# Attention over paged keys: keys turned and split once in DRAM instead of per tile on TensorE

### Which function is being tuned?

```python
q = rope(rmsnorm(x @ Wq.T, q_norm_w)); k = rope(rmsnorm(x @ Wk.T, k_norm_w)); v = x @ Wv.T
kc = k_cache[block_table].reshape(bsz, 512, HK, D)      # 64 pages of 32 keys
vc = v_cache[block_table].reshape(bsz, 512, HK, D)
k_all = concatenate([kc, k], axis=1); v_all = concatenate([vc, v], axis=1)
scores = einsum('bqhd,bkhd->bhqk', q, k_all) * SCALE    # cached keys past cache_seqlens are masked
o = einsum('bhqk,bkhd->bqhd', softmax(scores), v_all)
x = x + o @ Wo.T
x = x + session_layer(x)                                # small, behind it
```

### Which lines change?

Keys come in already turned from the host's array (head dimension first, 8 pages to a chunk) and are split once per key-head pair into high and low parts in a DRAM tensor `kd`: nine chunks before the first tile, then one chunk every two tiles. Each page is one 64 KB block of 128 rows of 512 bytes. SyncE reads the page numbers of a sequence into registers and issues one transfer per page, 16 per sequence, 64 per tile, into `KK`, which has one buffer per sequence of a tile. GpSimd gathers values alone. The key transposes, their copy and their subtraction are gone; the scaling by 1/sum moves from ScalarE to VectorE; the last third of the queries is turned one slot later; queries turn in the PSUM bank that the keys had.

```diff
+        def load_k(e, p, t, b, lo, hi):
+            row = bass.at_runtime_partition(PAGE[0:1, lo:hi], t * BT + b)
+            _, ids = nc.values_load_multi_w_load_instructions(row, engines=(e.engine,), ...)
+            for i, page in enumerate(ids):
+                e.dma_start(KK[:, b, lo + i, :, :, :].rearrange("p h l k -> p (h l k)").bitcast(F32),
+                            kd[bass.ds(p * PAGES + page, 1)].rearrange("a d n -> d (a n)")).then_inc(d_k[b], 16)
+        def store_k(e, c, src):
+            e.dma_start(kd[bass.ds(c * CHUNK, CHUNK)].rearrange("g d n -> d g n"), ...).then_inc(d_kd, 16)
...
+            def keys(p, T, t, b, lo=0, hi=NPP):            # SyncE
+                if known(T) != 0:
+                    sp.wait_ge(t_s, done(T - 1, 2 * b + 1))
+                    sp.sem_inc(s_step, 1)
+                load_k(sp, p, t, b, lo, hi)
...
             # SyncE, a tile: load_tab, load_x, then
+                keys(p, T, t, 3)
+                # even tiles: KIN <- kT[c]; odd tiles: store_k(c, KOUT)
                     acc_out(p, T - 2, t - 2)
                     acc_in(p, t - 1)
+                    keys(p1, T + 1, t1, 0, 0, NPP // 2)
+                    keys(p1, T + 1, t1, 0, NPP // 2, NPP)
+                    keys(p1, T + 1, t1, 1)
+                    keys(p1, T + 1, t1, 2)
...
-                        out=KV[:, b, blk, :], out_offset=None, in_=kv,     # GpSimd, rows of 2 KB
+                        out=VV[:, b, blk, :], out_offset=None, in_=vc,     # rows of 1 KB
...
-                copy(PB[:, u % 2, :], PB[:, u % 2, :], scale=RS[:, u % UN:u % UN + 1]).then_inc(a_norm, 1)
+                nc.vector.tensor_scalar(PB[:, u % 2, :], PB[:, u % 2, :], RS[:, u:u + 1], None, ALU.mult).then_inc(v_norm, 1)
...
-        SLOTS = {"end": (1, 2, 4), "squares": (2, 3, 5), "normalise": (3, 4, 6), "turn": (5, 6, 7)}
+        SLOTS = {"end": (1, 2, 4), "squares": (2, 3, 5), "normalise": (3, 4, 6), "turn": (5, 6, 8)}
...
             def scores(T, u, par):
-                pe.wait_ge(v_ktl, done(T, u))
-                pe.wait_ge(g_new, done(T, u))
-                for i in range(2):
-                    last = product(pSC[:, i, :], [(qh, ql, KT[:, u % 2, 0, keys], KT[:, u % 2, 1, keys])], range(3), 3)
+                if hk == 0:
+                    pe.wait_ge(d_k[b], (T + 1) * (NPP * 16))
+                    pe.wait_ge(g_new, T * BT + (b + 1))
+                for lo, hi in ((0, EDGE), (EDGE, SLOTS_K)):       # 9 and 8 pages of 32 keys
+                    kh, kl = (KK[:, b, lo:hi, hk, i, :] for i in range(2))
+                    last = product(dst, [(qh, ql, kh, kl)], range(3), 3)
-            def kt(T, u):
-                    last = turn(pKT[:, k * P:(k + 1) * P], KV[:, b, k, hk * D:(hk + 1) * D], IDENT[:, :])
```

More of the change, by code:

```diff
@@ L43 @@
 WC = QC + KC + VC
-ROW = KC + VC
+SLOTS_K = NPP + 1
+CHUNK = 8
+CHUNKS = PAGES // CHUNK
+AHEAD = CHUNKS + 1
 UN = 2 * BT
@@ L67, with cond_resid_kernel @@
 C_ALL = C_PAIR + NP
-def cond_resid_kernel(nc, x, xT, wqkv, wo, norm_w, kv, table, lens, lens_b, sess_c, sess_b, chan, seq,
+def cond_resid_kernel(nc, x, xT, wqkv, wo, norm_w, kT, vc, pages, table, lens, lens_b, sess_c, sess_b, chan, seq,
                       w_sess, b_sess, w2, b2, cst, out):
@@ L84, in cond_resid_kernel @@
         XH, XL = sb("XH", [P, CH, P], F32R), sb("XL", [P, CH, P], F32R)
-        KV = sb("KV", [P, BT, BLK, ROW])
-        KT = sb("KT", [P, 2, 2, KEYS], F32R)
+        KK = sb("KK", [P, BT, SLOTS_K, 2, 2, S], F32R)
+        VV = sb("VV", [P, BT, BLK, VC])
+        KIN = sb("KIN", [P, CHUNK * 2 * S])
+        KOUT = sb("KOUT", [P, CHUNK, 2, 2, S], F32R)
+        PAGE = sb("PAGE", [B, NPP], I32)
         PB = sb("PB", [P, 2, KEYS])
@@ L126, in cond_resid_kernel @@
         FREQ = PTS[:, 1, 3, 0:HALF]
[L129 to L134, removed]
+        VF = VV[:, :, :, :].rearrange("p b k c -> p (b k c)")
+        X1 = VF[:, 0:2048].rearrange("p (i n) -> p i n", i=4)
+        XM = VF[:, 2048:3072].rearrange("p (i n) -> p i n", i=2)
+        Z = VF[:, 3072:4096].rearrange("p (i n) -> p i n", i=2)
+        Y = PB[:, :, :].rearrange("p i k -> p (i k)")[:, 0:1024].rearrange("p (i n) -> p i n", i=2)
+        HB = [a.rearrange("p (h n) -> p h n", h=2)
+              for a in (PTS[:, :, :, :].rearrange("p i k n -> p (i k n)"), PN[:, :, :].rearrange("p u n -> p (u n)"))]
         WS = QU[:, 0:1024].rearrange("p (t n) -> p t n", t=NT)
@@ L149, in cond_resid_kernel @@
         pS = bank("pS", [P, 1024])
-        pKT, pPT, pO, pPN = (bank(n, [P, 512]) for n in ("pKT", "pPT", "pO", "pPN"))
+        pQ, pPT, pO, pPN = (bank(n, [P, 512]) for n in ("pQ", "pPT", "pO", "pPN"))
         pF = [bank(f"pF{i}", [P, 512]) for i in range(2)]
         pH = [[pS[:, 0:HID], pS[:, HID:2 * HID]], [pPT[:, :], pO[:, :]]]
-        pY = [pKT, pPN]
-        SPLIT = KEYS // 2
-        pSC = pS[:, :].rearrange("p (i n) -> p i n", i=2)[:, :, 0:SPLIT]
+        pY = [pQ, pPN]
+        EDGE = 9
+        S_FROM = HID - EDGE * S
+        pSC = pS[:, S_FROM:S_FROM + KEYS]
         accd = nc.dram_tensor("accd", (NP + 1, NT, P, HID), F32, kind="Internal").ap()
         tabd = nc.dram_tensor("tabd", (NT, P, 4 * D), F32, kind="Internal").ap()
+        kd = nc.dram_tensor("kd", ((NP * CHUNKS + 2) * CHUNK, P, 4 * S), F32, kind="Internal").ap()
         d_idx, d_cst, d_small, d_x0, d_tab, d_xr, d_acc, d_out, d_wo = (
@@ L165, in cond_resid_kernel @@
         d_w = [sem(f"d_w{i}") for i in range(4)]
[L166 to L172, removed]
+        d_k = [sem(f"d_k{i}") for i in range(BT)]
+        d_v = [sem(f"d_v{i}") for i in range(BT)]
+        d_kin = [sem(f"d_kin{i}") for i in range(AHEAD)]
+        d_kd, d_page = sem("d_kd"), sem("d_page")
+        d_tabs = [sem(f"d_tabs{i}") for i in range(NT // 2)]
+        t_s, t_pt, t_pv, t_qkv, t_op, t_qt = (sem("t_" + n) for n in ("s", "pt", "pv", "qkv", "op", "qt"))
+        a_kh, a_pt, a_exp, a_oth, a_qkv, a_qth, a_xh, a_wh, a_woh, a_sin = (
+            sem("a_" + n) for n in ("kh", "pt", "exp", "oth", "qkv", "qth", "xh", "wh", "woh", "sin"))
+        v_kl, v_pn, v_max, v_norm, v_otl, v_rs, v_ss, v_var, v_qn, v_v = (
+            sem("v_" + n) for n in ("kl", "pn", "max", "norm", "otl", "rs", "ss", "var", "qn", "v"))
         v_qtl, v_xl, v_wl, v_wol, v_op, v_mask, v_idx, v_angle, v_tabs, v_own = (
             sem("v_" + n) for n in ("qtl", "xl", "wl", "wol", "op", "mask", "idx", "angle", "tabs", "own"))
-        g_rstd, g_u, g_rope, g_new = (sem("g_" + n) for n in ("rstd", "u", "rope", "new"))
+        g_rstd, g_u, g_rope, g_new, g_kl = (sem("g_" + n) for n in ("rstd", "u", "rope", "new", "kl"))
         v_step, g_step, s_step = (sem(n) for n in ("v_step", "g_step", "s_step"))
@@ L187, in pairs, with rest @@
         def pairs(e, tile, after):
-            def rest(p, T0, nxt):
+            def rest(p, T0, c0, nxt):
                 with e.Fori(0, (NT - 4) // 2) as i:
[L194 to L200, removed]
+                    tile(p, T0 + i * 2 + 2, i * 2 + 2, 0, 2, nxt, c0 + i + 1 if nxt else None)
+                    tile(p, T0 + i * 2 + 3, i * 2 + 3, 1, 2, nxt, c0 + i + 1 if nxt else None)
+                tile(p, T0 + NT - 2, NT - 2, 0, 1, nxt, c0 + NT // 2 - 1 if nxt else None)
+                tile(p, T0 + NT - 1, NT - 1, 1, 0, nxt, c0 + NT // 2 - 1 if nxt else None)
+            tile(0, 0, 0, 0, 2, True, AHEAD)
+            tile(0, 1, 1, 1, 2, True, AHEAD)
             with e.Fori(0, NP - 1) as p:
[L202 to L205, removed]
+                rest(p, p * NT, p * CHUNKS + AHEAD, True)
+                tile(p + 1, p * NT + NT, 0, 0, 2, True, p * CHUNKS + (AHEAD + CHUNKS))
+                tile(p + 1, p * NT + (NT + 1), 1, 1, 2, True, p * CHUNKS + (AHEAD + CHUNKS))
+            rest(NP - 1, (NP - 1) * NT, 0, False)
             after(NP * NT)
@@ L286, in load_w, with kin, kout, by_page @@
             e.dma_start(AREAS[AREA[k]], src).then_inc(d_w[AREA[k]], 16)
+        def load_k(e, p, t, b, lo, hi):
+            row = bass.at_runtime_partition(PAGE[0:1, lo:hi], t * BT + b)
+            _, ids = nc.values_load_multi_w_load_instructions(
+                row, engines=(e.engine,), min_val=0, max_val=PAGES - 1,
+                skip_runtime_bounds_check_because="the DMA itself checks its address against kd")
+            for i, page in enumerate(ids):
+                e.dma_start(KK[:, b, lo + i, :, :, :].rearrange("p h l k -> p (h l k)").bitcast(F32),
+                            kd[bass.ds(p * PAGES + page, 1)].rearrange("a d n -> d (a n)")).then_inc(d_k[b], 16)
+        def kin(c):
+            return KIN[:, :] if c == AHEAD - 1 else KIN0[:, c, :]
+        def kout(c):
+            if c == AHEAD - 1:
+                return KOUT[:, :, :, :, :]
+            n = CHUNK * 4 * S
+            return KOUT0[:, c * n:(c + 1) * n].rearrange("p (g h l k) -> p g h l k", g=CHUNK, h=2, l=2)
+        def by_page(a):
+            return a.rearrange("p (g h k) -> p g h k", g=CHUNK, h=2)
+        def store_k(e, c, src):
```

(190 more changed lines are left out.)

55 lines of the change are left out of this document (26 added, 29 removed).

### Where does the old version spend its time?

How to read it: one execution, slowest core, us unless ns; L and a number is a source line. 1 busy time by engine, 2 the same in 40 slices (tenths; PEclk the granted TensorE clock), 3 DMA queues, 4 the chain that set the end, 5 groups by cost and what they waited for, 6 DMA issues and landing times.

```text
span 2701.3 us, 56250 instructions
## 1 busy us (share of the span) xinstructions
PE 2526.1 (94%) x17409; PEld 2277.0 (84%) x17409; DVE 1875.8 (69%) x5799; ACT 1767.9 (65%) x3696; POOL 1861.8 (69%) x2325
## 2 busy tenths in 40 slices
PE   3899999999999999999898999999999999999998
PEld 3788888898888988898788988898888898888883
DVE  7667766766767766766766767766767766776756
ACT  3666666666666666666666666666667666666655
POOL 4667777776667767777766777777767776777760
PEclk7999999999999999999999999999999999999999
DMA  6554444445354444445444444444445445444443
GB/s 213 162 147 135 119 136 143 123 132 192 110 158 132 122 136 144 124 131 152 153 149 136 123 136 144 121 133 146 153 141 161 124 132 148 133 119 136 141 118 113
DMA packets 137646, 376.17 MB, mean 139 GB/s; under 512 B 24032, under 2 KB 24432, under 8 KB 137456
## 3 DMA queue, kind: packets, MB, share of 16 engines
q0 software_dynamic: 82464, 269.04, 34.7%
q1 hardware_dynamic: 53824, 103.25, 11.8%
q10 hardware_dynamic: 1232, 2.36, 0.3%
HBM read 349.39 MB, written 29.36 MB: 140 GB/s over the span
## 4 chain that ended last, share of the span: by engine, by line
PE 65%; DVE 12%; POOL 10%; issue 8%; ACT 2%; DMA 2%; DVEq 0%; POOLq 0%; SPq 0%; ACTq 0%
PE pF L1010 23%; PE pO L1106 13%; PE pS L1010 11%; PE pKT L1079 5%; PE pPT L1090 5%; POOL QU L491 4%; POOL KV L458 3%; PE pO L1107 3%; POOL QU L497 2%; DVE QU L783 2%; PE pF L1056 2%; DVE QU L793 2%; DVE KT L723 2%; PE pPN L1091 1%; DMA KV<-in_kv,IDXC 1%
## 5 line engine op out<-in xcount | busy, mean ns | idle before, releaser
L458 POOL DMA_INDIRECT KV<-in_kv,IDXC x1024 | 1063.0, 1038 | 523.4 <-PE pO L1107 232.4
L741 DVE CUSTOM_DVE_ANT_0 PB<-pS,MASK 128x544 f32<-128x544 f32 x512 | 370.6, 724 | 553.1 <-PE pS L1010 546.9
L551 ACT ACTIVATE KT<-pKT 128x512 fp32r<-128x512 f32 x512 | 306.4, 598 | 454.2 <-PE pKT L1079 453.8
L1106 PEld LDWEIGHTS pO<-PTS,KV 128*128 128x128 f32 x4096 | 522.7, 192 | 38.4 <-DVE OTL L723 12.3
L1106 PE MATMUL pO<-PTS,KV 128*128 128x128 f32 x4096 | 544.8, 276 | 6.7 <-DVE OTL L723 6.6
L551 ACT ACTIVATE PB<-PB,RS 128x544 f32<-128x544 f32 x512 | 382.8, 748 | 126.8 <-DVE RS L758 126.0
L1010 PE MATMUL pS<-KT,QTH 128*128 128x272 f32 x2048 | 450.4, 310 | 16.3 <-POOL KT L473 7.3
L572 ACT ACTIVATE PB<-PB,BIAS 128x544 f32<-128x544 f32 x512 | 384.7, 751 | 34.4 <-DVE BIAS L741 33.9
L723 DVE TENSOR_TENSOR KT<-pKT,KT 128x512 fp32r<-128x512 f32 x512 | 351.0, 686 | 12.4 <-ACT KT L551 10.4
L1010 PE MATMUL pF<-WH,XH 128*128 128x512 f32 x768 | 317.3, 413 | 28.2 <-DVE WL L723 17.5
L1010 PEld LDWEIGHTS pS<-KT,QTH 128*128 128x128 f32 x2048 | 318.2, 191 | 19.6 <-issue 19.3
(11 more groups left out here) (102 smaller groups left out, 4632.7 us busy)
## 6 DMA issues: line engine op xcount, KB each, us to landing
KV<-in_kv,IDXC POOLq DMA_INDIRECT x1024, 3.5
ACC<-accd SPq DMA_DIRECT2D x64, 256.0 KB
accd<-ACC SPq DMA_DIRECT2D x64, 256.0 KB, 3.5
XR<-in_xT SPq DMA_DIRECT2D x63, 256.0 KB
TAB<-tabd SPq DMA_DIRECT2D x63, 256.0 KB, 2.7
STAGE<-in_wo SPq DMA_DIRECT2D x16, 512.0 KB, 4.1
QU<-in_wqkv SPq DMA_DIRECT2D x13, 512.0 KB, 5.5
tabd<-KV SPq DMA_DIRECT2D x4, 1024.0 KB, 4.4
```

Source lines behind the costliest of these rows:

```text
L458: nc.gpsimd.indirect_dma_start(out=KV[:, b, blk, :], out_offset=None, in_=kv, in_offset=bass.IndirectOffsetOnAxis(ap=IDXC[:, par, n:n + 1] ...
L551: return nc.scalar.activation(dst, src, ACT.Copy, **kw)
L741: nc.vector.tensor_tensor_reduce(out=out, in0=pSC, in1=m, scale=-SCALE, scalar=3e38, op0=ALU.add, op1=ALU.min, accum_out=BIAS[:, u:u + 1]) ...
L1106: mm(pO[:, 0:P], KV[:, b, k, KC + hk * D:KC + (hk + 1) * D], PTS[:, u % 2, k, :], start=(k == 0), stop=False)
```

### What were the times without the change?

| | |
|---|---|
| device time, median of 3 runs | 2702.88 us (2701.43 to 2705.35) |
| the profiled execution, span | 2701.3 us |
| TensorE busy with matmuls | 2526.1 us, 94% of the span |
| VectorE, ScalarE, GpSimd busy | 69%, 65%, 69% |
| `KT<-pKT,KT` on VectorE (key subtraction) | x512, mean 686 ns |
| `KT<-pKT` on ScalarE (key copy) | x512, mean 598 ns |
| `PB<-PB,RS` on ScalarE (scaling) | x512, mean 748 ns |
| DMA | 376.17 MB, of it 269.04 MB gathered by GpSimd's queue |

### Did it help?

Slower: a run takes 17.2% more time than it did.

The kernel after the change takes 3166.64 us (3164.63 to 3168.37, 4 runs) against 2702.15 us before in the same runs: a ratio of 1.1716, 95% interval 1.17 to 1.1733. It is slower by 464 us. Slower was forecast too, but by only 77 us, at 2,780 us, and the measured time lies outside the forecast's range of 2,450 to 3,000 us.

What follows compares the result with a forecast made beforehand. SyncE's queue was taken as the limit, with TensorE waiting for keys: 41 us a tile times 64 is 2,624 us, plus 202 us of the rest less overlap, put at 2,800 us; predicted 2,780 us, range 2,450 to 3,000.

Steps and rivals of the forecast that it cites:

- SyncE's tile: SyncE's queue, in order: 64 page transfers, four old issues, accumulator wait and five page-number reads, 37 to 45 us a tile.
- an estimate of 0.42 to 0.54 us: SyncE's queue: estimated cost of each added page transfer; 64 cost 27 to 35 us a tile.
- the row of transfers that waited for nothing: Profile before: two transfers with computed addresses that wait for nothing start 0.54 us apart, 0.34 us of it the issue.
- The other issues: SyncE's queue: four old issues per tile besides the page transfers, put at 2 us.
- The wait for the accumulator: SyncE's queue: wait for the accumulator's store, 219.8 us over 64 tiles or 3.4 us each.
- the five reads of page numbers: SyncE's queue: five reads of page numbers into registers per tile, priced by no row, put at 1 us each.
- the 202 us of the rest: Kernel before outside its tiles: 2,703 - 64 x 39.08 = 202 us, less overlap that the chunk work also uses.
- The gain on TensorE: TensorE's path: key transposes removed, 512 units at 0.44 us, 225 us; a tile falls to about 35 us.
- the case that TensorE stays the limit: Steady tiles: SyncE fits in 35 us with about 0.4 us a page and short reads; kernel 2,470 us; faster 0.45.
- The small pieces: Key transfers: the keys' bytes double, in pieces of 512 bytes, which may add to SyncE's time; no size given.

### Why the prediction had the direction right and the size wrong

- **The main cause was named.** The forecast said that SyncE, with 64 more transfers per tile in one queue, becomes the limit and that TensorE waits for keys. With two pages per transfer, all bytes kept but lookups halved too, the kernel took 2514.92 us; with all transfers kept and an eighth of the bytes it took 3100.1 us, against 3166.64 us for the change as made; with all transfers, lookups and bytes kept and a quarter of the transfers issued by ScalarE it took 2730.01 us. The number of transfers and lookups that SyncE handles one after the other is what made the kernel slower by 464 us; its queue took 63% of the chain that ended last.
- **The direction was a narrow call.** The forecast gave slower 0.51 and faster 0.45: its 37 to 45 us for SyncE's tile (four sequences and one pair of key heads) lie on both sides of the 39.08 us that a tile took before.
- **The step that failed was SyncE's tile.** It was put at 37 to 45 us, with 41 us carried on. From the first to the last scores 64 tiles took 3081.6 - 64.4 = 3,017 us, 47.1 us each, where before they took 2619.2 - 52.3 = 2,567 us, 40.1 us each (matmuls of the scores, before and after: count, shortest, median and longest in ns, first and last start). Six us more than forecast in each of 64 tiles make up practically all of the 387 us between 2,780 us and the measured time.

```profile
L1010 PE MATMUL pS<-KT,QTH x2048: 282/290/575, 52.3 to 2619.2; 128*128 128x272 f32 x187
L1103 PE MATMUL pS<-KK,QTH x2048: 280/294/604, 64.4 to 3081.6; 128*128 128x256 f32 x94, 128*128 128x288 f32 x93
```

- **Three terms of that tile were too small.** In the steady stretch tiles of about 45 and 48 us take turns; the one taken apart here lasted 45.22 us. Its pages cost 0.525 us each, 33.6 us. The middle of an estimate of 0.42 to 0.54 us had given 31 us; the row of transfers that waited for nothing had said 0.54 us, and no row stood behind 0.42 us. The other issues, five with the one for the chunk of keys and not four, and the gaps around them took about 3.6 us, not 2 us. The third term was put at nothing: at the end of 22 of the 64 tiles, where a loop begins its body again, SyncE issued nothing for about 3 us; such a tile lasted 48.47 us. The tiles around a change of weights were longer still, up to 59.65 us. The wait for the accumulator was put a little too high (3.4 us, measured 2.6 us), and the five reads of page numbers about right (5 us, measured about 5.2 us with their gaps). With eight page numbers read once for the whole kernel, which also takes nearly all address arithmetic out of the tiles, the shorter kind of tile fell by 7.3 us and the kernel to 2732.42 us.
- **The range did not hold the forecast's own terms.** 64 x 45 us with the 202 us of the rest is 3,082 us, above the upper end of 3,000 us.
- **The gain on TensorE was sized about right and never seen.** About 35 us a tile and 2,470 us were forecast for the case that TensorE stays the limit, which was not the case carried on. With two pages per transfer a tile is 35.30 us and the kernel takes 2514.92 us, 190 us below the kernel before. The transposes taken off TensorE turned into waits for SyncE: 257.2 us at the scores and 284.9 us at the product with the values.
- **The small pieces were a minor term.** The forecast said that twice the key bytes in 512-byte pieces may add to the time. Cutting the bytes to an eighth brought 67 us in the change as made, where pages then also started 0.506 us apart instead of 0.525 us, and 20 us with two pages per transfer.
- **A visible stall was not a cause.** TensorE stood 8 us behind a chunk of keys that ScalarE had to split and waited for. With the chunk sent for a tile earlier, ScalarE's wait for it fell from 154.7 to 1.1 us, and the kernel took 3169.47 us all the same: TensorE's wait for pages of keys rose from 257.2 to 392.7 us.

### What carries over to other kernels?

Price a queue like an engine: transfers times the distance at which they start in the trace when nothing is waited for, address arithmetic and register reads included, and compare the sum with the tile of the engine it feeds. Sum every tile of the loop's body and its end, not the cheapest tile alone. Here, where many small transfers met one queue, half as many of twice the size gained 652 us and a second queue for a quarter of them 437 us, while an eighth of the bytes gained 67 us. When the chain runs through one queue, a long stall of another engine may be only the place where the lateness shows; moving it shows whether it is the cause.

### What did the runs show of the hardware?

- Issuing a page cost SyncE's queue nearly the same whether it carried 64 KB or 8 KB: the instruction took 0.33 us and 0.32 us. The Trainium skill, "DMA: Bandwidth & Descriptors", section "Bandwidth", says that transfers under 64 KB are dominated by their descriptors; its table there is of transfers issued by GpSimd. No run here tests that: the 8 KB transfers had an eighth of the bytes and an eighth of the 512-byte pieces, and the price, paid in the issuing queue, hardly changed.
- A read of sixteen page numbers from SBUF into registers took 0.98 us and of eight 0.53 us, so about 0.056 us for each further number. ScalarE's reads of four took 0.316 us (median). The Trainium skill, "DMA: Bandwidth & Descriptors", section "Latency and other measured facts", gives such a load a floor of about 600 ns; the measured 0.316 and 0.53 us lie below it.
- Where a loop begins its body again, SyncE's chain has a gap of "issue" of 2.82 us (at 1228.17 us after the change; 22 such gaps, 2.43 to 3.31 us), and 3.05 us with the page numbers read once. Behind the last pass of the inner loop it is missing: there the next table starts 0.35 us after the last page (at 1510.23 us). Why the gap takes 3 us was not tried.
- TensorE's clock fell while it waited. In four stretches of 3 us after the stall shown above (columns: us, busy time and count of TensorE's matmuls, its weight loads, VectorE, ScalarE and GpSimd, granted clock, DMA share, GB/s):

```profile
1243.00:1246.00 3.00, 0.00 (x0) 0.00 (x0) 0.10 (x1) 0.76 (x2) 0.00 (x0) 0.89 0.62 181
1246.00:1249.00 3.00, 0.18 (x1) 0.18 (x2) 2.93 (x7) 0.92 (x3) 1.65 (x1) 0.50 0.39 110
1249.00:1252.00 3.00, 3.00 (x14) 3.00 (x15) 2.90 (x14) 1.48 (x5) 2.65 (x4) 0.50 0.39 112
1252.00:1255.00 3.00, 3.00 (x22) 2.68 (x21) 2.02 (x8) 1.32 (x4) 2.61 (x4) 0.97 0.60 181
```

  The engine had stood since 1240.7 us; the clock was at its lower level, 0.50 of full speed, when work came back. The eight matmuls of one product with the values took 2.07 us then (from 1248.82 us) and 1.06 us six microseconds later (from 1254.73 us). The same 15,361 matmuls were busy 2473.6 us at a mean granted clock of 0.898 in the change, and 2329.9 us at 0.975 with two pages per transfer. No run shows that the change lost time by it: SyncE set its pace.
